# Layer 0, second half of a four-layer graph network: each indirect transfer on GpSimd waits for the landing of its predecessor of the same kind

### What does this kernel compute?

```python
h = relu(layernorm(x))
def gnn_layer(h, W, b):
    h = h @ W.T + b
    return relu(segment_sum(h[src], dst, num_segments=10000))
x = x + gnn_layer(gnn_layer(h, W1, b1), W2, b2)   # layer 0
# layers 1, 2 and 3 follow: x = x + layer_n(relu(layernorm(x)), ...)
```

### Which lines change?

Ahead of each gather of `G` in the second half GpSimd waits until the gather of `G` for the tile before has landed; it does the same for `xr`, and for the stores of rows. The three kinds don't wait for each other. The buffers, the order of the issues, and the first half are as they were.

```diff
@@ -1034,14 +1034,22 @@
         @block.gpsimd
         def _(pool):
+            def landed(sems, ring, t):
+
+                if t >= 0:
+                    pool.wait_ge(sems[t % ring], 16 * (t // ring + 1))
+
             def start_fetch(T):
                 s = T.slot(U)
                 wait(pool, s_summed, T.t - 3)
+                if second:
+                    landed(s_G, U, T.t - 1)
                 fetch(pool, G[s][:, :], src, index(g, "D", T, 0)).then_inc(s_G[s], 16)
 
             def residual(T):
                 s = T.slot(U)
                 wait(pool, s_rows, T.t - 3)
+                landed(s_x, U, T.t - 1)
                 fetch(pool, xr[s][:, :], io.x, index(g, "D", T, 1)).then_inc(s_x[s], 16)
 
             def scales(T):
@@ -1053,6 +1061,7 @@
                 s = T.slot(RING)
                 if second:
                     pool.wait_ge(ln.s_bias, T.t // QUAD + 1)
+                    landed(s_put, RING, T.t - 1)
                 else:
                     pool.wait_ge(s_rows, T.t + 1)
                 put_rows(pool, g.xs[0] if second else g.h1, index(g, "D", T, 2), rows[:, s, :], N - 1)\
```

### What did one profiled run look like?

One profiled execution on the slowest core, in us unless ns is written; L12 is line 12 of the kernel. 1 busy time (PEld: TensorE's weight loads), 2 busy tenths in 40 slices (PEclk: granted clock), 3 DMA queues, 4 the chain that ended last, 5 costly groups with the idle time before them and its releaser, 6 DMA issues. The chain is left out here.

```text
span 2942.1 us, 48010 instructions
## 1 busy us (share of the span) xinstructions
PE 2538.2 (86%) x13886; PEld 2156.6 (73%) x13886; DVE 2011.3 (68%) x5233; ACT 1401.4 (48%) x2905; POOL 1738.1 (59%) x1867
## 2 busy tenths in 40 slices
PE   4555269997878786799999987999999979999998
PEld 3434158886767665799999976888888768888886
DVE  7777656663545444487877886888888846666666
ACT  1556235543656554555555533433333245555554
POOL 1656335554565555577777746877777555555554
PEclk9999999998999988899999998999999989999999
DMA  8677533334333433334333324333333244445443
GB/s 251 201 206 208 154 115 112 111 119 121 104 114 116 131 130 107 126 116 128 109 116 121 111 73 131 129 115 115 113 116 109 80 135 155 151 152 154 151 155 115
DMA packets 146046, 388.08 MB, mean 132 GB/s; under 512 B 34372, under 2 KB 34692, under 8 KB 145315
## 3 DMA queue, kind: packets, MB, share of 16 engines
q0 software_dynamic: 101408, 304.38, 33.2%
q1 hardware_dynamic: 43442, 80.04, 8.8%
q10 hardware_dynamic: 1056, 2.10, 0.2%
HBM read 261.83 MB, written 149.12 MB: 140 GB/s over the span
## 5 line engine op out<-in xcount | busy, mean ns | idle before, releaser
L824 PE MATMUL b_po<-parts,b_Thi 128*128 128x512 f32 x320 | 144.7, 452 | 69.6 <-issue 38.1
L1565 PE MATMUL c_pu<-c_Zhi,parts 128*128 128x256 f32 x640 | 182.7, 285 | 5.3 <-DVE c_Zlo L1490 5.3
L1567 PE MATMUL c_pu<-c_Zhi,parts 128*128 128x256 f32 x640 | 182.5, 285 | 0.0
L1566 PE MATMUL c_pu<-c_Zlo,parts 128*128 128x256 f32 x640 | 181.3, 283 | 0.0
L845 POOL DMA_INDIRECT f_Gsrc<-rows,indexS x80 | 79.2, 990 | 167.3 <-PE f_phsrc L2061 161.4
L1979 ACT ACTIVATE f_Mhi<-f_pm 128x512 fp32r<-128x512 f32 x80 | 47.9, 599 | 266.6 <-DVE f_pm L2012 256.7
L2003 DVE TENSOR_TENSOR f_Hlosrc<-f_phsrc,f_Hhisrc 128x512 fp32r<-128x512 f32 x80 | 55.4, 692 | 168.0 <-ACT f_Hhisrc L1973 125.9
L814 DVE SCALAR_TENSOR_TENSOR b_carry<-b_carry,keylastD,b_pt 128x4 f32<-128x4 f32 x80 | 17.4, 218 | 211.5 <-PE b_pt L1282 133.6
L1727 ACT CAST d_Hhi<-d_ph 128x512 fp32r<-128x512 f32 x80 | 46.8, 585 | 228.0 <-PE d_ph L1841 223.7
L849 POOL DMA_INDIRECT h<-a_rows,indexD x80 | 80.5, 1006 | 123.2 <-ACT a_rows L1148 115.7
L1457 ACT ACTIVATE c_pu<-c_pu,c_b1col 128x256 f32<-128x256 f32 x160 | 61.8, 450 | 164.6 <-PE c_pu L1567 164.6
(11 more groups left out here) (461 smaller groups left out, 9813.6 us busy)
## 6 DMA issues: line engine op xcount, KB each, us to landing
rows<-r_xt SPq DMA_DIRECT2D x40, 520.0 KB
h<-q_zerorow SPq DMA_DIRECT2D x80, 256.0 KB
r_xt<-in_x SPq DMA_DIRECT2D x80, 256.0 KB
selrowsD<-selD SPq DMA_DIRECT2D x1, 2640.0 KB
selrowsS<-selS SPq DMA_DIRECT2D x1, 2640.0 KB
q_keyrowD<-in_dst POOLq DMA_DIRECT2D x1, 2560.0 KB, 17.1
q_keyrowS<-in_src POOLq DMA_DIRECT2D x1, 2560.0 KB
o_wstage<-in_L_W ACTq DMA_DIRECT2D x2, 1024.0 KB
```

What stands on the lines that cost most here:

```text
L824: ins = pe.matmul(out, hi[:, c, :], whi[:, c, :], start=start and c == 0, stop=False, skip_group_check=preset)
L1565: pe.matmul(psum_u[:, o, :], g.Whi[2][:, c, cols], Zhi[:, c, :], start=c == 0, stop=False)
L1566: pe.matmul(psum_u[:, o, :], g.Whi[2][:, c, cols], Zlo[:, c, :], start=False, stop=False)
L1567: ins = pe.matmul(psum_u[:, o, :], g.Wlo[2][:, c, cols], Zhi[:, c, :], start=False, stop=c == C - 1)
```

### What were the times without the change?

| what | value |
|---|---|
| time, median of 3 | 2945.08 us (2943.94 to 2946.03) |
| profiled execution | 2943.93 us, span 2942.1 us |
| busy PE / DVE / ACT / POOL over the span | 86% / 68% / 48% / 59% |
| first gather and last store of the stage (starts) | 713.14 us, 1170.99 us |
| PE busy, 731 to 785 us | 48.43 of 54 us, DMA engines 0.37 busy |
| PE busy, 839 to 893 us | 45.78 of 54 us, DMA engines 0.38 busy |

### What was predicted before the run?

The prediction took gathers finishing late beside newer transfers to bound the groups with stores. Nine groups, each 7 us shorter (37 us), save 63 us; it forecast 2885 us, range 2845 to 2965 us.

### Did it help?

About level: a run takes 0.31% more time than it did.

| | before | after |
|---|---|---|
| time, median | 2944.38 us (28 runs) | 2951.95 us (27 runs) |
| lowest and highest | 2937.34, 2953.42 us | 2946.29, 2960.9 us |
| ratio | | 1.0031, 95% interval 1.0024 to 1.0039 |
| profiled execution | 2943.93 us, span 2942.1 us | 2956.02 us, span 2954.2 us |

The change makes the kernel 0.3% slower, 7.6 us by the medians. The profiled execution after is longer by 12.1 us of span; it lies above the median of its kernel, so the profile shows where the time goes and the medians show how much it is. From the first instruction of the next layer on, the two profiles take 1767.7 us (before) and 1767.4 us (after), so the whole difference lies ahead of it.

A forecast was written before the change was run, and what follows sets the result against it.

The forecast's parts named there:

- The bound: Stage with stores: a group of eight tiles takes 44.13 us, with 11.8 us lost in two or three tiles after each burst.
- their gathers finish late: Groups with stores: the missing 11.8 us were read as gathers slowed by newer gathers and stores let in beside them.
- Holding transfers back: Stage with stores: at most one G, one xr and one store in flight, against up to a dozen transfers sharing; 63 us gained.
- nine groups of 37 us in place of 44: Groups with stores: eight steps and about 2 us for scales give 37 us, 7 less each, 63 us in all.
- estimate of 4.4 us for a step of GpSimd: GpSimd with the waits: a step lasts as long as the slowest landing, estimated at 4.4 us with three transfers in flight.
- 2.47 us of idle time behind the last store: End of the stage: GpSimd goes on 2.47 us behind the last store, used to read how long a landing takes.
- the prediction's own 3.5 us for a landing: End of the stage: a landing takes about 3.5 us from the start of its issue with little beside it.
- The way to the other side that was named: Gathers slow by themselves: 6.5 us with two others in flight, 54 us a group, about 3035 us; slower overall had chance 0.25.

### Why was the prediction wrong?

**Main cause of the outcome.** The kernel became 0.31% slower because the last stores of the stage, which only wait for one another, were put in series. Each store starts 3.4 us behind the one ahead in place of 1.3 us. The wait ahead of the last seven stores alone costs 17.0 us (2958.71 against 2941.74 us); the full change without those seven waits is 8.4 us faster than before (2935.49 against 2943.88 us). The two together are +8.6 us, and +7.6 us were measured.

**The bound was read rightly in its place, wrongly in its cause.** The prediction said that of the 44.1 us that a group of eight tiles takes with stores, 11.8 us go in two or three tiles in which a sum comes late. They do. (A sum is TensorE's sum over the edges of one tile, a group of eight matmuls that VectorE and GpSimd wait for.) It said that these sums are late because their gathers finish late, as newer gathers and stores share the DMA engines. This is the step that failed. In the kernel before, the gather issued at 861.21 has its last recorded landing signal at 864.4, and VectorE got the sum made of it at 878.67, 14 us later. With the change in place, the gather of one tile took at most 4.1 us (issued at 868.92, landed by 873.04, since the next one had to wait for it), TensorE's matmuls on it are recorded from 873.34 to 874.40, and VectorE got the sum at 886.50. The prediction had measured from the gather to VectorE and put the whole distance down to the gather, though TensorE's records lie between the two: in the kernel before, the matmuls of the sum that VectorE takes at 878.67 end in the record at 868.35. It also took the releaser that the row names, a transfer, at its word; the semaphore that VectorE waits for there is TensorE's, and its signal came at 878.65. What was late is TensorE's signals, five of which came within 0.31 us though the ends of their records are spread over 10 us.

**Holding transfers back gave little of the forecast.** The forecast was nine groups of 37 us in place of 44, 63 us in all. Its estimate of 4.4 us for a step of GpSimd that waits for landings was near, since the gathers start 4.1 us apart (868.92, 873.04, 877.17), but a group is not paced by it: in the profiles eight groups took 44.3 us each, as against 44.2. With the waits ahead of the gathers alone the ratio to the kernel before is 1.0003 (0.9993 to 1.0013). All waits but those of the last seven stores give 8.4 us. By difference these 8 us belong to the waits ahead of the stores in the middle, which were not tried alone; why they give something stays open.

**The term that the sum lacked.** The end of the stage was used to read a landing (2.47 us of idle time behind the last store), but the eight stores in front of it were not asked what the new wait does to them. By the prediction's own 3.5 us for a landing and the 1.3 us between issues, seven steps come to 7 x 2.2 = 15 us. (The landing itself is shorter: the last signal of such a store comes 2.1 to 2.7 us after the start of its issue, and the next issue starts 0.8 us behind that signal.) This term was to be had from the rows, and it is the one that set the sign.

**The way to the other side that was named** was gathers that take 6.5 us each and 3035 us in all. The kernel got slower in another way: in the middle of the stage the landings were no hindrance, as the ratio of 1.0003 with both kinds of gathers waiting shows. The measured 2951.95 us lies inside the stated range of 2845 to 2965 us, on the slow side of the time before; that is the width of the range and no merit of the mechanism.

**What the late sums go with.** A late sum leaves TensorE idle for 3 to 4 us, and its granted clock then falls to 1.2 GHz for 3.4 us, so that the next product takes 4.6 us in place of 3.0; with the two late sums of a group this makes up 11.3 of the 11.8 us. The late sums go with how long GpSimd issues indirect transfers without a gap. With two memsets (1.0 us) put into each step of GpSimd, no sum is late and the kernel takes 2902.05 against 2943.88 us, ratio 0.9857 (0.9843 to 0.9872), in spite of the added work. With scales and stores three steps later, so that GpSimd has no long pause to catch up on, the lateness falls to 1.0 to 1.6 us in about every second sum and the time to 2879.01 against 2941.74 us. With the stores left out (so the next layer reads old rows) GpSimd still issues eight gathers in a row behind its pause, and one sum in each group is 4.4 us late, at 2884.07 us in a single execution. The change left these rows of issues nearly as they were: it stretches the distance between two issues of a kind from 3.9 to 4.1 us, and leaves gaps of 0.3 to 0.6 us between most issues, where all were 0.3 us. Whether GpSimd's issuing or the traffic of its transfers holds the signals back, and by what in the chip, was not tried.

### What carries over to other kernels?

A wait for the transfer ahead costs next to nothing where the engine's own program already takes about as long as a landing (ratio 1.0003 here), and the full landing where the program has nothing else to do (17.0 us for seven waits): price it at the drain of the stage first, by the number of transfers there times (landing minus issue interval). When a consumer is late, look at the records of every engine between the transfer and the consumer before the transfer is blamed, and at what the consumer's instruction waits for in the program before a named releaser is believed. And an engine that stands still for a batch and then catches up in one unbroken run can slow others; spreading its work, or even adding to it, may be the gain (41.8 us here with 72 us of memsets added).

### What did the runs show of the hardware that was not expected?

- The signal of a finished matmul group reached VectorE and GpSimd up to 10.3 us (before) and 12.1 us (after) behind the end of its record, in stretches in which GpSimd issued indirect transfers in a long row, with gaps of 0.3 to 0.6 us. In the kernel with the stores left out the sum reached VectorE 1.7 us after the row ended (814.15 to 815.86). One of the two late sums of the kernel before came in the middle of a row (868.68), which this doesn't explain.
- An indirect store of 128 rows with no other work beside it costs 3.4 us from one to the next in the mean (3.1 to 3.6) when each waits for the last, 1.0 us of it the issue and some 2.5 us the wait. The Trainium skill (DMA: Bandwidth & Descriptors, the section on the anatomy of one DMA by the gpsimd path) fits 2.0 us plus the bytes over 436e3 for one such transfer; for 256 KB that is an estimate of 2.6 us. The trace agrees: six of the last eight stores have their last landing signal 2.6 to 2.7 us after the start of their issue, and the last two 2.1 and 2.3 us. Between that signal and the next issue lie another 0.8 us.
- The second gather of the stage after waited 10.51 us for the first, beside the load of a 1600 KB row table (`b_qrow`); the stage's first four gathers before the change landed 9.6 to 12.1 us after their issue. A landing of 3 us in the middle of a stage is no measure for one at its start. That the load is the cause was not tried.

```profile
710.96 0.99 POOL L845 DMA_INDIRECT b_G<-h,indexD  x1 [0.52 <-POOL b_rows L1089]
722.47 0.98 POOL L845 DMA_INDIRECT b_G<-h,indexD  x1 [10.51 <-DMA b_G<-h,indexD]
```
